# A graph network's edge preparation: repeats found by bit sets, places counted in halves of 64, and more of the tables built beside the pairs

### What does this kernel compute?

```python
row, col = edge_index                      # src, dst (sorted)
h = x @ W_enc.T + b_enc
for l in range(2):
    m = concatenate([h[row], h[col]], -1)
    m = relu(m @ Wm1[l].T + bm1[l])
    m = m @ Wm2[l].T + bm2[l]
    agg = segment_sum(m, col, 6250)
    upd = concatenate([h, agg], -1) @ Wu[l].T + bu[l]
    h = layer_norm(h + upd)
out = layernorm(x + h @ W_out.T + b_out)
```

### Which lines change?

The repeats are found with sets of bits. Each edge gets a bit for its source block (two words of 32 bits, `own`). `seen` joins the sets of the edges up to 1, then 2, 4, ... 32 back, masked by `within`, which tells whether an edge that far back still has the same target. An edge is a repeat if its bit is in the set just before it. Places are counted among 64 instead of 128, so `rep`, `oh_s` and `oh_p` have 64 columns instead of 128, a row has six halves of 64 instead of three tiles of 128, and `goods` has twice as many columns. 28 rows, not 45, share one PSUM bank of packed lists, so seven banks' worth are filled instead of four. Four chunks of the tables are done early, the other nine behind the pairs, one piece behind every pair until none is left.

```diff
-EARLY_CHUNKS = 9
+EARLY_CHUNKS = 4
+PACK = 28
+HALVES = 2 * CAP_TILES
...
-            V.tensor_scalar(key_i[:, :], dst_r[:, :], 3, 6, ALU.bitwise_and, ALU.logical_shift_left)
+            V.tensor_tensor(step_in[:, 1:], dst_r[:, 1:], dst_r[:, 0:whole - 1], ALU.subtract)
...
-            for b in range(HALO // 4):
-                half, at = b % 2, HALO - 8 - 8 * (b // 2)
-                earlier = bass.AP(key, half * (HALO + RUN) + at, [[pitch, 128], [2, 4], [1, RUN]])
-                if b == 0:
-                    link(V.tensor_tensor(same[:, 0, :, :], mine, earlier, ALU.is_equal))
-                else:
-                    link(V.tensor_tensor(same[:, 1, :, :], mine, earlier, ALU.is_equal))
-                    link(V.tensor_tensor(same[:, 0, :, :], same[:, 0, :, :], same[:, 1, :, :], ALU.max))
...
+            V.tensor_scalar(second[:, :], src_r[:, :], 32.0, -1.0, ALU.is_ge, ALU.mult)
+            link(V.tensor_scalar(src_r[:, :], src_r[:, :], 31, None, ALU.bitwise_and))
+            V.tensor_scalar(within[0][:, 1:], step_in[:, 1:], 0.0, -1.0, ALU.is_equal, ALU.mult)
+            link(V.tensor_tensor(bit[:, :], ones_i[:, :].broadcast_to([128, whole]), src_r[:, :], ALU.logical_shift_left))
+            link(V.tensor_tensor(own[:, 1, :], bit[:, :], second[:, :], ALU.bitwise_and))
+            link(V.tensor_tensor(own[:, 0, :], bit[:, :], own[:, 1, :], ALU.bitwise_xor))
+            held, reach, now = own, 1, 0
+            while reach < HALO:
+                here = within[now][:, reach:]
+                masked = V.tensor_tensor(back[:, :, reach:], held[:, :, 0:whole - reach],
+                                here.rearrange("p (o k) -> p o k", o=1).broadcast_to([128, 2, whole - reach]), ALU.bitwise_and)
...
+                if 2 * reach < HALO:
+                    to = 2 if now == 1 else 1
+                    V.tensor_tensor(within[to][:, 2 * reach:], within[now][:, 2 * reach:], within[now][:, reach:whole - reach],
+                                    ALU.bitwise_and)
+                    now = to
+                link(masked)
+                link(V.tensor_tensor(seen[:, :, reach:], held[:, :, reach:], back[:, :, reach:], ALU.bitwise_or))
+                held, reach = seen, 2 * reach
+            mine = within[0][:, HALO:]
+            link(V.tensor_tensor(back[:, :, HALO:], seen[:, :, HALO - 1:whole - 1],
+                                 mine.rearrange("p (o k) -> p o k", o=1).broadcast_to([128, 2, RUN]), ALU.bitwise_and))
+            link(V.tensor_tensor(back[:, :, HALO:], back[:, :, HALO:], own[:, :, HALO:], ALU.bitwise_and))
+            link(V.tensor_tensor(bit[:, HALO:], back[:, 0, HALO:], back[:, 1, HALO:], ALU.bitwise_or))
+            V.tensor_scalar(dup[:, :], bit[:, HALO:], 0.0, None, ALU.not_equal).then_inc(dup_ready, 1)
...
-                        last = mm(pack_ps[:, k % 2, to:to + CAP_TILES * 3], oh_p[:, q, :, first_j + j],
+                        last = mm(pack_ps[0:64, k % 2, to:to + HALVES * 3], oh_p[:, q, :, first_j + j],
...
-                        last = mm(t_ps[:, r % 4, 0:SPAN], oh_s[:, q, :, first_j + j], oh_d[:, q, :, first_j + j],
+                        last = mm(t_ps[0:64, r % 4, 0:SPAN], oh_s[:, q, :, first_j + j], oh_d[:, q, :, first_j + j],
...
-                if i % 2 and left:
+                if left:
                     late_piece(*left.pop(0))
...
-                        for j in range(CAP_TILES):
-                            for v, of in enumerate((s1, sl, rel1)):
-                                V.scalar_tensor_tensor(goods[:, k % 2, j, v, 0:at.stop - at.start], lt[:, at], float(j), of[:, at],
-                                                       ALU.is_equal, ALU.mult)
+                        for j in range(HALVES):
+                            last = V.tensor_scalar(in_half[:, j, 0:m], lt[:, at], float(j), None, ALU.is_equal)
+                        link(last)
+                        for v, of in enumerate((s1, sl, rel1)):
+                            V.tensor_tensor(goods[:, k % 2, :, v, 0:m], in_half[:, :, 0:m], spread_cols(of[:, at], HALVES), ALU.mult)
...
-                V.tensor_tensor(oh_p[:, q, :, 0:n], rep[:, :, 0:n], spread_cols(place[:, now], 128), ALU.is_equal)
+                V.tensor_tensor(oh_p[:, q, :, 0:n], rep[:, :, 0:n], spread_cols(place[:, now], 64), ALU.is_equal)
...
+                halves = pack_ps[0:64, k % 2, 0:n * 6].rearrange("p (e h v) -> p e h v", h=2, v=3)
+                V.tensor_copy(packed[0:64, 0:n, :], halves[:, :, 0, :])
+                V.tensor_copy(packed[64:128, 0:n, :], halves[:, :, 1, :]).then_inc(pack_taken, 1)
```

More of the change, by code:

```diff
@@ L57, in __init__ @@
         self.segs = -(-self.rows // SEG)
+        self.packs = -(-self.rows // PACK)
         self.pad_rows = self.segs * SEG
@@ L175, in build @@
         pro = ExitStack()
-        rep = sb("rep", [128, 128, 2 * ROW_TILES], bf16, pro)
+        rep = sb("rep", [128, 64, 2 * ROW_TILES], bf16, pro)
+        ones_i = sb("ones_i", [128, 1], i32, pro)
         tri = sb("tri", [128, 128], bf16, pro)
@@ L191, in build @@
         src_r = sb("src_r", [128, HALO + RUN], i32, rows1)
-        key_i = sb("key_i", [128, HALO + RUN], i32, rows1)
-        key = sb("key", [128, 2, HALO + RUN], bf16, rows1)
-        gap = sb("gap", [128, 2, RUN], fp32, rows1)
+        step_in = sb("step_in", [128, HALO + RUN], i32, rows1)
+        second = sb("second", [128, HALO + RUN], i32, rows1)
+        bit = sb("bit", [128, HALO + RUN], i32, rows1)
+        within = [sb("within", [128, HALO + RUN], i32, rows1), second, step_in]
+        own = sb("own", [128, 2, HALO + RUN], i32, rows1)
+        seen = sb("seen", [128, 2, HALO + RUN], i32, rows1)
         with ExitStack() as counted:
-            rep_i = sb("rep_i", [128, 128, 2 * ROW_TILES], i32, counted)
-        same = sb("same", [128, 2, 4, RUN], bf16, rows1)
+            rep_i = sb("rep_i", [128, 64, 2 * ROW_TILES], i32, counted)
+        back = sb("back", [128, 2, HALO + RUN], i32, rows1)
         rows1.close()
@@ L216, in build @@
         temps.close()
-        goods = sb("goods", [128, 2, CAP_TILES, 3, SEG * ROW_TILES], bf16, tiles1)
+        goods = sb("goods", [128, 2, HALVES, 3, PACK * ROW_TILES], bf16, tiles1)
+        in_half = sb("in_half", [128, HALVES, PACK * ROW_TILES], bf16, tiles1)
         oh_d = sb("oh_d", [128, 2, SPAN, 2 * ROW_TILES], bf16, tiles1)
-        oh_s = sb("oh_s", [128, 2, 128, 2 * ROW_TILES], bf16, tiles1)
-        oh_p = sb("oh_p", [128, 2, 128, 2 * ROW_TILES], bf16, tiles1)
-        packed = sb("packed", [128, SEG * CAP_TILES, 3], fp32, tiles1)
+        oh_s = sb("oh_s", [128, 2, 64, 2 * ROW_TILES], bf16, tiles1)
+        oh_p = sb("oh_p", [128, 2, 64, 2 * ROW_TILES], bf16, tiles1)
+        packed = sb("packed", [128, PACK * CAP_TILES, 3], fp32, tiles1)
         lrel_b = sb("lrel_b", [128, P.pad_rows * CAP_TILES], bf16, tiles1)
@@ L526, in _ @@
             pool.iota(part_i[:, 0:1], pattern=[[0, 1]], base=0, channel_multiplier=1).then_inc(iotas_made, 1)
-            pool.iota(rep_i[:, :, :], pattern=[[1, 128], [0, 2 * ROW_TILES]], base=1, channel_multiplier=0).then_inc(iotas_made, 1)
+            pool.iota(rep_i[:, :, :], pattern=[[1, 64], [0, 2 * ROW_TILES]], base=1, channel_multiplier=0).then_inc(iotas_made, 1)
             pool.memset(ab_parts[:, :, :, :, :], 0.0).then_inc(stage_filled, 1)
@@ L674, in pair @@
                 for r in range(2 * i, min(2 * i + 2, R)):
-                    k, first_j = r // SEG, (r % 2) * ROW_TILES
-                    if r % SEG == 0 and k >= 2:
+                    k, first_j = r // PACK, (r % 2) * ROW_TILES
+                    if r % PACK == 0 and k >= 2:
                         pe.wait_ge(pack_taken, k - 1)
                     for j in range(ROW_TILES):
-                        to = (r % SEG) * CAP_TILES * 3
-                        col = (r % SEG) * ROW_TILES + j
-                        last = mm(pack_ps[:, k % 2, to:to + CAP_TILES * 3], oh_p[:, q, :, first_j + j],
+                        to = (r % PACK) * HALVES * 3
+                        col = (r % PACK) * ROW_TILES + j
+                        last = mm(pack_ps[0:64, k % 2, to:to + HALVES * 3], oh_p[:, q, :, first_j + j],
                                   goods[:, k % 2, :, :, col:col + 1].rearrange("p t v o -> p (t v o)"),
                                   start=(j == 0), stop=(j == ROW_TILES - 1))
-                    if r % SEG == SEG - 1 or r == R - 1:
+                    if r % PACK == PACK - 1 or r == R - 1:
                         last.then_inc(pack_ready, 1)
@@ L702, in _ @@
             pe.wait_ge(bt_kept, NC)
-            pe.wait_ge(ix_ready, P.segs)
+            pe.wait_ge(ix_ready, P.packs)
             for k in range(0, R, LREL_ROWS):
@@ L1113, in _ @@
             dve.wait_ge(rows_in_r, 32)
-            here, before1, before64 = dst_r[:, HALO:], dst_r[:, HALO - 1:HALO + RUN - 1], dst_r[:, 0:RUN]
-            V.tensor_tensor(gap[:, 0, :], here, before1, ALU.subtract)
```

(51 more changed lines are left out.)

### What did one profiled run look like?

How to read it: one execution, slowest core, us unless ns; L and a number is a source line. 1 busy time by engine, 2 the same in 40 slices (tenths; PEclk the granted TensorE clock), 3 DMA queues, 4 the chain that set the end, 5 groups by cost and what they waited for, 6 DMA issues and landing times.

```text
span 2633.7 us, 35616 instructions
## 1 busy us (share of the span) xinstructions
PE 1997.2 (76%) x11598; PEld 1194.1 (45%) x11598; DVE 2323.3 (88%) x3163; ACT 1513.6 (57%) x1412; POOL 1301.0 (49%) x1094
## 2 busy tenths in 40 slices
PE   5839887747787777877778773777777787887776
PEld 2328777724444444444444451444444444444444
DVE  9988889859889899898889872999998989999996
ACT  2310000047767777677766853777776767777763
POOL 2000000067756666666666504776676766666630
PEclk9999999999889999998889875999998989889997
DMA  4411000075545555456555526555555545555541
GB/s 140 103 48 31 21 19 9 5 233 167 163 133 158 162 165 161 139 157 167 160 149 149 134 67 200 162 155 155 165 157 144 163 124 159 163 152 148 153 104 39
DMA packets 259157, 341.22 MB, mean 130 GB/s; under 512 B 158769, under 2 KB 190873, under 8 KB 258969
## 3 DMA queue, kind: packets, MB, share of 16 engines
q1 hardware_dynamic: 124794, 232.26, 29.2%
q0 software_dynamic: 34560, 70.85, 10.9%
q10 hardware_dynamic: 99616, 35.79, 5.2%
HBM read 302.20 MB, written 36.55 MB: 129 GB/s over the span
## 4 chain that ended last, share of the span: by engine, by line
DVE 32%; PE 31%; issue 17%; ACT 8%; ACTq 6%; DMA 3%; DVEq 1%; SPq 1%
PE ps L797 12%; DVE d_acc L1360 10%; DVE t_sum L1347 9%; PE ps L820 5%; ACTq L914 5%; DVE pre L1376 4%; ACT oh L1037 3%; PE ps L689 3%; PE ps L681 2%; ACT tb L1026 2%; PE ps L585 2%; PE ps L809 2%; DVE oh_s L1226 1%; DMA b_win<-b_table 1%; DMA b_table<-ab_parts 1%
## 5 line engine op out<-in xcount | busy, mean ns | idle before, releaser
L551 POOL DMA_INDIRECT rows<-a_table,src_ix x1080 | 1286.3, 1191 | 1234.5 <-issue 793.5
L797 PE MATMUL ps<-oh,a_win 128*128 128x508 bf16 (+1 forms) x3822 | 985.4, 398 | 250.0 <-DVE t_sum L1347 161.3
L1347 DVE TENSOR_TENSOR t_sum<-ps,bt 128x1016 f32<-128x1016 f32 (+3 forms) x650 | 738.9, 1137 | 73.8 <-PE ps L797 52.7
L1360 DVE SCALAR_TENSOR_TENSOR d_acc<-t_sum,d_acc 128x1016 f32<-128x1016 f32 (+1 forms) x624 | 707.0, 1133 | 0.2
L797 PEld LDWEIGHTS ps<-oh,a_win 128*128 128x128 bf16 x3822 | 373.4, 108 | 718.8 <-issue 258.3
L1026 ACT ACTIVATE tb<-tb,part 128x2032 bf16<-128x2032 bf16 (+3 forms) x338 | 606.7, 1796 | 15.1 <-DMA tb<-t_dram 15.1
L1037 ACT ACTIVATE oh<-tb,part 128x2032 bf16<-128x2032 bf16 (+3 forms) x338 | 607.2, 1797 | 13.1 <-issue 9.0
L1048 ACT ACTIVATE pre<-pre 128x384 f32<-128x384 f32 x360 | 186.6, 519 | 459.5 <-DVE pre L1376 419.2
L820 PEld LDWEIGHTS ps<-oh_e,pre 128*128 128x128 f32 x2160 | 316.5, 210 | 66.6 <-issue 26.1
L820 PE MATMUL ps<-oh_e,pre 128*128 128x42 f32 x2160 | 312.3, 291 | 21.3 <-ACT pre L1048 12.4
L809 PE MATMUL ps<-b_win,oh_t 128*128 128x128 bf16 x1080 | 125.7, 228 | 197.5 <-DVE pre L1376 172.1
(11 more groups left out here) (154 smaller groups left out, 1533.3 us busy)
## 6 DMA issues: line engine op xcount, KB each, us to landing
tb<-t_dram SPq DMA_DIRECT2D x288, 508.0 KB
lrel_w<-lrel_dram SPq DMA_DIRECT2D x90, 384.0 KB
rows<-a_table,src_ix POOLq DMA_INDIRECT x1080
b_win<-b_table SPq DMA_DIRECT2D x360, 31.5 KB
ap_dram<-ab_parts ACTq DMA_DIRECT2D x50, 192.0 KB
a_win<-ap_dram SPq DMA_DIRECT2D x14, 672.0 KB, 14.7
b_table<-ab_parts ACTq DMA_DIRECT2D x100, 84.0 KB
a_table<-a_full ACTq DMA_DIRECT2D x50, 128.0 KB
```

The costliest lines, as they stand in the source:

```text
L551: pool.indirect_dma_start(out=rows[:, n % ROW_SLOTS, t * FEAT:(t + 1) * FEAT], out_offset=None, in_=a_table[layer][:, :], in_offset=bass.I ...
L797: last = mm(dense_ps[:, 2 * (uu % 2) + i, 0:w], a_win[:, s, t, :], oh[:, gg % TB_SLOTS, at:at + w], start=(t == 0), stop=(t == PARTS - 1))
L1347: V.tensor_tensor(unit_cols(t_sum[:, uu % 2, :], n, w), dense_ps[:, b:b + n, 0:w], spread_cols(at_chunk(bt, c), n), ALU.add).then_inc(t_re ...
L1360: V.scalar_tensor_tensor(d_acc[:, 0:n * w], t_sum[:, uu % 2, 0:n * w], 0.0, d_acc[:, 0:n * w], ALU.max, ALU.add).then_inc(d_ready, 1)
```

### What were the times without the change?

| what | us |
|---|---|
| median of the runs | 2626.8 |
| the profiled execution's own time | 2635.53 |
| span of its profile | 2633.7 |
| VectorE busy in the span | 2323.3 |
| search for repeats on VectorE, `gap` to `dup` | 16.86 to 146.18 |
| walk through the pairs, first `goods` to the last row's `acc` | 187.87 to 520.4 |
| VectorE's own work for one pair, where it waits for nothing | 3.29 |
| end of the preparation (`acc` emptied again) | 533.6 |

### What was expected?

VectorE was taken to set the preparation's end, with TensorE bounding the changed walk at about 328 us instead of 333. The terms 52 + 2 + 5 = 59 us gave 2567 us, range 2543 to 2592.

### What happened to the run time?

Slower: a run takes 5.0% more time than it did.

| | before | after |
|---|---|---|
| median of the runs, us | 2626.8 (2625.56 to 2627.65, 4 runs) | 2758.64 (2750.56 to 2762.25, 4 runs) |
| profiled execution's own time, and span | 2635.53, 2633.7 | 2757.98, 2756.2 |
| search for repeats, `gap` to `dup` | 16.86 to 146.18 | 14.73 to 99.31 |
| walk through the pairs, to the copy of `acc` behind it | 187.87 to 521.81 | 132.45 to 651.52 |
| end of the preparation | 533.6 | 663.3 |

The ratio is 1.0498, 95% interval 1.0474 to 1.0522: the kernel is 132 us slower. Up to the walk it is 55 us ahead; the walk grows from 333.9 to 519.1 us, by 185 us. The two layers behind the preparation take 2100 and 2093 us in the two profiles. The profile of before is itself 8.7 us over the median of its runs.

What follows compares the result with a forecast made beforehand.

Steps and rivals of the forecast that it cites:

- The search on VectorE: Preparation, search for repeats on VectorE alone: the new search takes 85 us instead of 129, 44 us less.
- The 7.4 us wait: Preparation, behind the search: VectorE no longer waits 7.4 us for the turned marks, as four chunks end by about 90 us.
- 54 in the sum: Ahead of the walk: 52 us from the search and the wait together, some 2 us from the halved tables of numbers.
- VectorE's work for a pair: Walk through the pairs: the 1.35 us `oh_p` pass halves, VectorE's work falls from 3.29 to about 2.65 us a pair.
- TensorE's time for a pair: Walk: a pair stays at 2.5 us of TensorE if 64 columns load no faster than 128.
- the lower end of the range: Whole kernel, 2543 us: loading 64 columns faster than 128 gives up to 22 us more.
- the strongest way to slower: Walk, TensorE: smaller weights load dearer by 20 ns on each of 3240 products, 65 us more, 2632 us; slower 0.03.
- The rest of the walk: Walk: TensorE's own 322 us plus some 10 for `goods` and unpackings, given as about 328 us instead of 333.
- The 97 us for the tables' pieces: Walk, TensorE: 69 pieces, half of them heavy, stand behind the pairs instead of 29, some 97 us.
- Moving the tables: Preparation: four early chunks instead of nine end by about 90 us; 69 pieces instead of 29 stand behind the pairs.
- the 52 us that the sum counted for the earlier marks: Ahead of the walk: 44 us from the faster search and the lost 7.4 us wait, together 52 us.

### Why was the prediction wrong?

The prediction was 2567 us, 60 us faster, with 0.95 on faster; the kernel took 2758.64 us, 132 us slower. The main cause is the narrowing of the one-hot weights from 128 to 64 columns. A product with 64 columns takes TensorE 121 ns, where one with 128 had taken 59 to 81; a pair of rows rises from 2.54 to 4.36 us, 90 pairs by 164 us. With the weights of the changed kernel filled up with zeros to 128 columns, and nothing else undone, the kernel took 2594.74 us: 164 us less, and 1.5% faster than before. That accounts for 164 of the 192 us by which the prediction missed; most of the other 28 lie in the rest of the walk (below).

- **The search on VectorE: right.** It was put at 85 us instead of 129, and took 84.6. The 7.4 us wait behind it went, and the walk began 55 us earlier (54 in the sum).
- **VectorE's work for a pair: right, and without effect in the changed kernel.** It was to fall by the halved `oh_p` pass, which went from 1.35 to 0.75 us; VectorE then waited 255.6 us in the walk for TensorE.
- **TensorE's time for a pair: the step that failed.** The sum kept the 2.5 us of before, "if 64 columns load no faster than 128", as though half the columns could at worst cost the same; the lower end of the range hoped for less. The prediction did name dearer loads of the smaller weights as the strongest way to slower, at 20 ns a product and a chance of 0.03. The runs showed 40 ns more for the products into t and 62 for those into the lists, 51 on average. TensorE, busy 282 of 334 us in the walk before, became the bound, busy 510 of 519 us. In the walk before all products of the pairs had 128 columns, so no row priced 64; a hint stood in the tables' pieces, whose bf16 weights of 127 columns took 191 ns to load against 151 for the 128 columns of the products into t. A variant of the kernel before, in which the products into t took 64, 96, 127 and 128 columns by turns, shows that it is a step: 137 ns at 64 columns, 178 at 96, 234 at 127 and 80 at 128.
- **The rest of the walk: undersized.** Even with 128 columns the walk took 354 us, 20 more than before the change; the prediction had 328, 5 less than before. Its terms, 322 us of TensorE's own work and some 10 for filling `goods` and unpacking, add up to 332 and not to 328, so that by its own terms the kernel would have been at 2571 us. The 97 us for the tables' pieces were right (98.5 us with 128 columns, summed from start to start). What was too small is the waiting: TensorE stood 20.6 us for VectorE's one-hot matrices, 5.9 before the first product and 14.7 at nine later pairs. The rest of the excess was not broken down.
- **Moving the tables: neither gain nor loss.** With 128 columns, doing four chunks of tables early instead of nine brought the walk 54 us forward and made it 50 us longer; 2594.74 us with the move and 2597.49 without it can't be told apart. So the 52 us that the sum counted for the earlier marks did not last to the end of the walk; what the change is worth with 128 columns and without the move, 31 us, came from the walk, 30 us shorter than before. With 64 columns, putting the tables back left 2751.75 us.

The Trainium skill, TensorE: Matmul & The Clock Gate, section "Weight-path perf modes — Fast Weight Load (FWL) and DoubleRow", has a fast weight load that is on when there are 128 weights and they aren't fp32. The traces agree: 80 ns at 128 columns, 234 at 127. That it is this mode which the narrow weights lose is argued from the page and the step at 128; no run here shows the mode itself.

### What carries over to other kernels?

A smaller operand is not always a cheaper one: weights of less than 128 columns cost more per product in this kernel than full ones, so columns that aren't needed are better zeroed once and loaded along. When work is taken off the engine that sets the pace, look at the other's slack first (here 2.5 us of TensorE beside 3.3 us of VectorE for a pair, with the tables' pieces on top) and price each new form of instruction on that engine; a form that the trace before doesn't have deserves a wide range on both sides. Work moved off the front of a stage comes back where it is put, unless that place has slack: here 54 us gained in front became 50 us behind.

### What did the runs show of the hardware?

- With narrow weights a product's time rises with their columns: 137 ns at 64, 178 at 96 and 234 at 127, which is 1.8 to 2.1 ns for a column (121 ns, 1.9 for a column, where all products of the pairs had 64). The columns that move didn't matter there: 18 and 42 both took 121 ns. With 128 columns of weights they did (60 to 62 and 80 ns). The Trainium skill, TensorE: Matmul & The Clock Gate, section "LDWEIGHTS (loading the stationary operand)", gives a load columns / 1.2 ns, 0.83 ns for a column; the measured time of a product is more than twice that. The weights here lie 18 elements apart; whether that matters wasn't tried.
- The granted clock in the records did not show in these products. With 64-column weights, nine chunks of tables early and a piece behind every second pair, the records have the lower level (0.50, 1.2 GHz) through the whole walk, from some 40 us on, after TensorE had been busy 4.87 of 10 us; yet the nines start as far apart as at 1.00 in the changed kernel. TensorE's timeline of that kernel, and its busy times with the clock behind those of POOL:

```profile
303.84 1.24 PE L689 MATMUL ps<-goods,oh_p 128*64 128x18 bf16 x9
304.93 1.27 PE L697 MATMUL ps<-oh_d,oh_s 128*64 128x42 bf16 x9
306.02 1.24 PE L689 MATMUL ps<-goods,oh_p 128*64 128x18 bf16 x9
```

```profile
300.00:400.00 100.00, 100.00 (x733) 92.15 (x733) 53.14 (x130) 6.54 (x12) 0.00 (x0) 0.50 0.06 14
```

Nine products take 1.09 us there too. The variant with four widths has the lower level in its records as well (0.50), and its nines of 128 columns take 0.72 us, against 0.73 at 1.00 in the kernel before. So the recorded level was not used to explain any time here.
